# A hybrid layer on one core: the scan's input transposes, its product and the scan's start two slots further behind their job

### Which function is being tuned?

```python
x = X
x = x + attention(layernorm(x))     # xpos rotary, softmax, weights times 0.9**|i-j|
x = x + moe(layernorm(x))           # 64 experts of width 32, top 8, and 2 shared MLPs of width 256
x = x + scan(layernorm(x))
x = x + moe(layernorm(x))           # the same weights again

def scan(x):                        # over 512 tokens in order, state of 32 per batch
    Bu = x @ B_w.T + B_b
    Du = x @ D_w.T + D_b
    state = tanh(state * exp(A) + Bu[t])     # for t = 0 .. 511, one after the other
    return states @ C_w.T + C_b + Du
```

### Which lines change?

Three numbers change. The transposes of the scan's input go from 12 to 14 slots behind the end of job (0, c), the product `bu` from 14 to 16, and the first step of the scan from 15 to 17 behind the end of job (0, 1); the statistics at 8 and the applies at 9 stay.

```diff
@@ -90,7 +90,7 @@
 for _i in range(TI):
-    SCAN.append(max(end(0, 2 * _i + 1) + 15, SCAN[-1] + SCAN_SLOTS if SCAN else 0))
+    SCAN.append(max(end(0, 2 * _i + 1) + 17, SCAN[-1] + SCAN_SLOTS if SCAN else 0))
@@ -122,7 +122,7 @@
 FINISH = {"evacuate": 5, "transpose": 7, "add": 7}
-SCAN_IN = {"stats": 8, "aggregate": 9, "transpose": 12, "bu": 14}
+SCAN_IN = {"stats": 8, "aggregate": 9, "transpose": 14, "bu": 16}
 SCAN_OUT = {"direct": 0, "product": 1, "add": 2}
```

### What does the profiler show before the change?

How to read it: one execution, slowest core, us unless ns; L and a number is a source line. 1 busy time by engine, 2 the same in 40 slices (tenths; PEclk the granted TensorE clock), 3 DMA queues, 4 the chain that set the end, 5 groups by cost and what they waited for, 6 DMA issues and landing times.

```text
span 724.0 us, 10200 instructions
## 1 busy us (share of the span) xinstructions
PE 677.1 (94%) x2929; PEld 455.6 (63%) x2929; DVE 510.4 (70%) x1612; ACT 441.0 (61%) x1170; POOL 327.6 (45%) x322
## 2 busy tenths in 40 slices
PE   2899999799898989899989999998999999999997
PEld 1566676567665656566656566565756567777774
DVE  2688887585848686968686876878586867586653
ACT  2345443557464767676767657676667673766673
POOL 1353442345555555554554625263526252636342
PEclk9999999999999999999999999999999999999999
DMA  9200000376474746465473729090917483749390
GB/s 313 80 2 1 1 1 2 82 165 148 99 159 89 156 91 146 102 134 116 97 151 89 159 60 202 25 223 13 223 28 176 86 180 83 160 107 205 89 224 16
DMA packets 50400, 81.18 MB, mean 112 GB/s; under 512 B 6052, under 2 KB 14760, under 8 KB 49960
## 3 DMA queue, kind: packets, MB, share of 16 engines
q1 hardware_dynamic: 50056, 79.02, 49.0%
q10 hardware_dynamic: 288, 1.51, 0.5%
HBM read 76.31 MB, written 4.19 MB: 111 GB/s over the span
## 4 chain that ended last, share of the span: by engine, by line
PE 59%; DVE 18%; ACT 9%; POOL 6%; issue 5%; DMA 2%; POOLq 0%; SPq 0%; DVEq 0%
PE bank L918 12%; PE bank L934 6%; PE bank L935 6%; PE bank L936 6%; PE bank L839 5%; DVE hid L722 4%; DVE u L746 4%; PE bank L864 4%; PE bank L855 4%; PE bank L888 3%; ACT st L603 3%; PE bank L915 3%; POOL xns L466 3%; PE bank L909 3%; PE bank L910 3%
## 5 line engine op out<-in xcount | busy, mean ns | idle before, releaser
L524 POOL TENSOR_TENSOR hid_lo<-hid,hid_hi 128x512 fp32r<-128x512 f32 x112 | 143.3, 1280 | 283.2 <-ACT hid_hi L597 277.2
L587 ACT ACTIVATE bank<-bank,b 128x512 f32<-128x512 f32 x256 | 166.9, 652 | 70.7 <-PE bank L936 69.1
L722 DVE TENSOR_TENSOR hid<-bank,spread 128x512 f32<-128x512 f32 x256 | 174.5, 683 | 47.5 <-ACT bank L587 40.4
L918 PE MATMUL bank<-hid,w 128*128 128x512 f32 x366 | 186.5, 591 | 0.0
L934 PE MATMUL bank<-xh,w1l 128*128 128x512 f32 x320 | 177.6, 555 | 1.5 <-DVE hid L722 1.3
L746 DVE SCALAR_TENSOR_TENSOR u<-st,aexp,bank 128x2 f32<-128x2 f32 x512 | 107.6, 210 | 87.3 <-ACT st L603 87.1
L603 ACT ACTIVATE st<-u 128x2 f32<-128x2 f32 x512 | 104.3, 204 | 101.5 <-DVE u L746 100.3
L935 PE MATMUL bank<-xl,w1h 128*128 128x512 f32 x320 | 126.1, 394 | 0.0
L936 PE MATMUL bank<-xh,w1h 128*128 128x512 f32 x320 | 126.0, 394 | 0.0
L934 PEld LDWEIGHTS bank<-xh,w1l 128*128 128x128 f32 x320 | 60.4, 189 | 40.1 <-issue 17.7
L597 ACT CAST hid_hi<-hid 128x512 fp32r<-128x512 f32 x137 | 83.3, 608 | 0.0
(11 more groups left out here) (99 smaller groups left out, 884.3 us busy)
## 6 DMA issues: line engine op xcount, KB each, us to landing
spread<-gates SPq DMA_DIRECT2D x256, 256.0 KB, 9.1
w<-W SPq DMA_DIRECT2D x2, 1280.0 KB, 8.8
res<-X SPq DMA_DIRECT2D x8, 256.0 KB, 7.0
gates<-gateT SPq DMA_DIRECT2D x16, 128.0 KB, 2.2
gateT<-gates SPq DMA_DIRECT2D x16, 128.0 KB, 6.1
out<-res SPq DMA_DIRECT2D x8, 256.0 KB, 9.4
rope<-ropes ACTq DMA_DIRECT2D x1, 1024.0 KB, 5.7
dtab<-Dtab ACTq DMA_DIRECT2D x1, 448.0 KB, 6.6
```

The lines of the kernel that those rows point to most:

```text
L524: nc.gpsimd.tensor_tensor(hid_lo[:, n % NPB], hid[:, n % NSB], hid_hi[:, n % NPB].bitcast(F32), ALU.subtract).then_inc(lo_pool, 1)
L587: nc.scalar.activation(act_out, hid_ps[n % NHP][:], ACT.Silu, bias=b1[:, j:j + 1]).then_inc(silu_ready, 1)
L722: nc.vector.tensor_tensor(hid[:, n % NSB], hid_ps[n % NHP][:], spread[:, r // GC % NGB, r % GC], ALU.mult).then_inc(gated_ready, 1)
L918: nc.tensor.matmul(y[:], w2[:, cols], hid[:, n % NSB], start=(j == 0), stop=(j == NH - 1)).then_inc(used, 1)
```

### How long did it take before?

| | |
|---|---|
| median time (3 runs) | 729.42 us (727.23 to 729.92) |
| profiled execution: time, span | 725.79 us, 724.0 us |
| PE busy | 677.1 us (94%) |
| DVE busy | 510.4 us (70%) |
| ACT busy | 441.0 us (61%) |
| POOL busy | 327.6 us (45%) |
| granted TensorE clock, mean | 0.999 |
| chain that ended last, by engine | PE 59%, DVE 18%, ACT 9%, POOL 6%, issue 5% |

### What was predicted before the run?

TensorE was taken as the busy engine, VectorE and the scan steps as holding the scan's jobs. Gains of 3.4 and about 4 us were summed to 7: 729.4 - 7 gives 722.5 us, 715 to 730 in 8 of 10 cases.

### Faster or slower?

Change in run time: -0.66%.

| | before | after |
|---|---|---|
| median time (6 runs each) | 727.34 us | 722.93 us |
| profiled execution: time, span | 725.79 us, 724.0 us | 725.54 us, 723.7 us |
| PE / DVE / ACT busy | 94 / 70 / 61% | 95 / 71 / 61% |
| chain: PE, DVE, ACT, POOL, issue | 59, 18, 9, 6, 5% | 64, 18, 8, 3, 4% |

The ratio is 0.9934 with a 95% interval of 0.9912 to 0.9956: 4.8 us less by the ratio, 4.4 us by the medians. The forecast was 722.5 us and 7 us gained; part of the match in the time itself comes from the kernel before, which came to 727.34 us over six runs where the first three gave 729.42.

The account below looks back on a forecast made before the run.

Parts of the forecast that it names:

- All eight waits vanish: TensorE's waits before the transposes of `xns`, 13.3 us in all, 2.0 at most, all vanish; two slots are 3.7 us.
- The two early waits: For the two half tiles entering before the scan runs, where VectorE is freer: the whole 1.7 us each, 3.4 us.
- The six later ones: For the six half tiles entering while the scan runs: 0.4 to 0.9 us gained each, about 4 us.
- two jobs that differed by 0.4 us: A job with scan input took 36.98 us; one without it, but with scan steps, 36.59 us.
- Moving the scan's start: The scan's first step comes two slots later; the sum of 7 us gained held no cost for it.
- the way to slower: 7 us not gained, a third of a microsecond more in each of 11 scan-step jobs: about 733 us; slower 0.08.
- The end of the kernel doesn't move back: The scan's last two outputs keep their slots, as the router's products had pushed them on before.

### Why was the prediction right, and what its sum left out?

The main cause: the move takes away eight waits of TensorE for the normalized rows that GpSimd makes for the scan's input, 13.3 us in all, but only the two that fall before the scan starts are given back nearly in full. Their stretch in the trace (two jobs) fell from 71.94 to 68.00 us, 3.9 us, against 4.4 us for the whole kernel (727.34 to 722.93 us). In the place of the other six came waits for the gated hidden tiles of VectorE and for the low parts that GpSimd makes from them. The scan's steps on VectorE and ScalarE are the reason: with the 512 steps left out of both kernels the same move gave 13.65 us. Neither engine is busy all the time in the eight jobs that hold these six half tiles (in the kernel before VectorE 75%, ScalarE 69%). In one place of the changed kernel a product stood because VectorE was at a 1.75 us reciprocal and two scan steps when a multiplication by the gates became ready.

- **All eight waits vanish, because two slots are longer than the longest wait: right.** The list has no wait for the normalized rows any more, against 13.3 us in 8.
- **The two early waits come back in full, 1.7 us each, 3.4 us: right, with the size a little low.** These two waits were 3.9 us together, not 3.4, as they are longer than the mean of the eight. The two jobs took 3.9 us less, and took just as little, 68.00 us, when only these two half tiles and the scan's start were moved. 0.3 us of that belongs to the later start of the scan (71.60 us with it alone), which leaves 3.6 us for the waits. The kernel with only these two and the start moved gained 3.1 us in all (724.04 against 727.17), with 9.6 us of the other waits still there.
- **The six later ones bring 0.4 to 0.9 us each, about 4 us: the mechanism was right, the size too large.** The reason given was that VectorE and the scan steps hold these jobs, and that TensorE released early would stand before the hidden tiles. It does: the weight loads' wait for the gated tiles rose from 16.1 to 28.6 us, and that for the low parts from 16.9 to 22.3 us, which the prediction did not name. But the term was read from two jobs that differed by 0.4 us, and then taken for up to twice that. With only the six moved and the scan's outputs for the third and fourth half tile as late as in the change, the gain was about 1 us (726.95 against 727.88, ratio 0.9985, 0.9970 to 1.0001), 0.15 us for each wait.
- **Moving the scan's start costs nothing in the likeliest case: missed.** The sum had no term for it; it stood only in the way to slower. With the start moved alone the kernel took 728.86 us against 727.17, ratio 1.0029 (1.0013 to 1.0045), and its trace was 0.9 us longer.
- **The end of the kernel doesn't move back: right.** The last five jobs took 163.37 us against 163.71.

The predicted terms make 3.4 and about 4, so 7.4 us, which the sum rounds to 7 (and 729.4 less 7 is 722.4, not 722.5). The terms as measured by the medians are 4.8 us for the first two half tiles (both kernels with the late start), 0.9 for the six, less 1.7 for the late start: about 4 us. By the traces they are 3.8, 1.0 and 0.9: 3.9 us. The whole change gained 4.4 us by the medians, 3.4 us in its trace, and 3.2 to 6.4 us by the interval of the ratio, so the terms account for it to about half a microsecond. That the forecast time of 722.5 us was met to half a microsecond is luck: the gain was 4.4 us and not 7, and the kernel before came to 727.34 us over six runs where the forecast started from 729.42.

What was misleading on the way: moving only the six later half tiles gave 723.34 us against 727.17, which looked like proof that the six waits pay. That kernel had also let one output of the scan slip three slots forward and the next one slot, because slots beside them had become free. With these outputs put late, the gain fell from 3.8 to about 1 us. So the earlier outputs, or their pairing with the moved transposes, are worth about 2.9 us by the medians and 2.1 us by the traces.

Open: why the late start of the scan costs time is not settled. It is not only the later slots of the outputs, as the job that grew most, from 40.39 to 41.23 us, kept the slots of both its outputs. Which of VectorE and ScalarE, both freed by leaving out the steps, or the chain of steps between them, sets the pace of the scan's jobs was not taken apart either.
